# A graph attention layer: TensorE's loop body becomes one head step of 24 equal pairs, the scaling stage moves to VectorE, the score columns move beside W

**Profiler page.** How to read it: one execution, slowest core, us unless ns; L and a number is a source line. 1 busy time by engine, 2 the same in 40 slices (tenths; PEclk the granted TensorE clock), 3 DMA queues, 4 the chain that set the end, 5 groups by cost and what they waited for, 6 DMA issues and landing times.

```text
span 2853.2 us, 101309 instructions
## 1 busy us (share of the span) xinstructions
PE 2453.9 (86%) x37842; PEld 2334.7 (82%) x37842; DVE 2432.1 (85%) x3869; ACT 2280.7 (80%) x2272; POOL 182.2 (6%) x142
## 2 busy tenths in 40 slices
PE   7996008989889989988988989899899899999997
PEld 4553008989889989988988989899899899999997
DVE  4444898999889889888988988998899898889887
ACT  3333339898889889888988988988898898989996
POOL 1221760000000000000000000000000000000000
PEclk9998558999999999999999999999999999999998
DMA  5554467565566555557555575555666564332222
GB/s 173 188 177 150 149 205 206 147 164 155 139 158 215 154 150 156 152 151 221 154 140 155 155 207 162 164 149 147 158 214 155 155 171 121 110 103 85 81 73 76
DMA packets 389994, 438.45 MB, mean 154 GB/s; under 512 B 164721, under 2 KB 337137, under 8 KB 389617
## 3 DMA queue, kind: packets, MB, share of 16 engines
q1 hardware_dynamic: 382704, 407.22, 50.9%
q0 software_dynamic: 6912, 25.17, 2.3%
HBM read 356.25 MB, written 38.34 MB: 138 GB/s over the span
## 4 chain that ended last, share of the span: by engine, by line
PE 30%; issue 21%; ACT 17%; DVE 15%; DVEq 3%; DMA 2%; ACTq 1%; POOL 0%; SPq 0%; POOLq 0%
PE banks L1021 30%; ACT arena L831 15%; DVE arena L884 5%; DVE arena L878 3%; DVE scratch L638 2%; DVE arena L864 2%; DMA arena<-parts_dram 1%; DVEq L878 1%; DVE scratch L672 1%; DVE adj_bytes L638 1%; ACT scratch L839 1%; ACT scratch L840 1%; DVE scratch L914 1%; ACTq L831 1%; DVEq L901 0%
## 5 line engine op out<-in xcount | busy, mean ns | idle before, releaser
L1021 PE MATMUL banks<-arena 128*128 128x130 f16 x36864 | 2209.3, 223 | 353.1 <-DVE arena L884 207.0
L1021 PEld LDWEIGHTS banks<-arena 128*128 128x128 fp8e5 x36864 | 2196.3, 99 | 367.4 <-issue 366.4
L831 ACT ACTIVATE arena<-arena,neg_s 128x1024 int8 (+1 forms) x1968 | 2079.8, 1139 | 273.0 <-DVE arena L884 256.2
L878 DVE SCALAR_TENSOR_TENSOR arena<-arena,pattern 128x512 int32<-128x512 int32 x1152 | 859.4, 746 | 212.3 <-PE banks L1021 188.4
L884 DVE SCALAR_TENSOR_TENSOR arena<-arena 128x512 int32<-128x512 int32 x1152 | 788.4, 684 | 0.0
L864 DVE TENSOR_SCALAR arena<-arena,neg_s 128x1024 uint8 (+1 forms) x336 | 251.9, 750 | 0.0
L466 PE MATMUL banks<-scratch 128*128 128x512 f32 x384 | 208.3, 634 | 0.0
L182 DVE TENSOR_SCALAR mask<-adj_bytes 128x1024 uint8<-128x1024 int32 x285 | 193.9, 687 | 6.3 <-DMA arena<-mask 3.8
L1077 POOL DMA_DIRECT2D out<-scratch x24 | 14.7, 618 | 2339.5 <-DVE scratch L955 2339.4
L901 DVE TENSOR_TENSOR arena<-banks,coef 128x520 f32<-128x520 f32 x192 | 128.5, 695 | 12.9 <-issue 8.0
L463 PEld LDWEIGHTS banks<-scratch 128*128 128x128 f32 x384 | 70.8, 190 | 83.1 <-issue 81.9
(11 more groups left out here) (78 smaller groups left out, 583.3 us busy)
## 6 DMA issues: line engine op xcount, KB each, us to landing
arena<-parts_dram SPq DMA_DIRECT2D x288, 520.0 KB, 4.0
adj_bytes<-in_adj SPq DMA_DIRECT2D x285, 512.0 KB, 4.7
arena<-s1t_dram SPq DMA_DIRECT2D x48, 512.0 KB, 4.1
parts_dram<-scratch SPq DMA_DIRECT2D x16, 1040.0 KB, 5.0
scratch<-in_x SPq DMA_DIRECT2D x24, 512.0 KB, 5.4
scratch<-in_x POOLq DMA_DIRECT2D x24, 512.0 KB, 8.2
out<-scratch POOLq DMA_DIRECT2D x24, 512.0 KB, 6.5
parts_dram<-adj_bytes SPq DMA_DIRECT2D x8, 1040.0 KB, 4.9
```

Of the source, the lines that this page charges most:

```text
L831: nc.scalar.activation(cmps[:, k % RING, :, e], s1b[:, bass.ds(s & 1, 1), :].rearrange("p a n -> p (a n)"), ACT.Sign, bias=neg_s2[:, 2 * k ...
L878: nc.vector.scalar_tensor_tensor(out=b32[:, slot, :], in0=cmp32[:, slot, :], scalar=pattern32[:, bass.ds(k * H + (s & (H - 1)), 1)], in1=a ...
L1021: last = nc.tensor.matmul(bank[t][:, which * HALF:(which + 1) * HALF], of[:, k % RING, t * P:(t + 1) * P, e], parts[:, k // CH, k % CH, e, ...
```

**Starting point.**

| | us |
|---|---|
| median of three runs | 2870.54 |
| the profiled execution, its span | 2854.78, 2853.2 |
| TensorE matmuls / VectorE / ScalarE / GpSimd busy | 2453.9 / 2432.1 / 2280.7 / 182.2 |
| stage 1 after its start, 40 to 280 us: TensorE / VectorE / ScalarE busy | 220.77 / 99.98 / 79.79 |
| stages 2 and 3 in the main, 280 to 430 us: TensorE / VectorE / GpSimd busy | 0.00 / 129.87 / 94.98 |
| 1000 to 1500 us of the main stage: TensorE / VectorE / ScalarE busy | 456.35 / 452.82 / 438.79 |
| 2440 to 2800 us, without adjacency work: TensorE / VectorE / ScalarE busy | 341.12 / 318.86 / 328.68 |
| two steps of the main stage, mean of 18 from 537.07 to 2353.06 us | 100.9 |
| VectorE, one sum of two 128x1040 float32 operands in the main stage (GpSimd idle), mean | 1.235 |

**Task.**

```python
N, D, H, F = 6144, 512, 8, 64          # nodes, features in, heads, features of one head
h0 = maximum(layernorm(x), 0)
h  = einsum('ni,hif->hnf', h0, W)      # float32
s1 = einsum('hnf,hf->hn', h, a1); s2 = einsum('hnf,hf->hn', h, a2)
scores = leaky_relu(s1[:, :, None] + s2[:, None, :], 0.2)
scores = where(adj[None] > 0, scores, -9e15)
att = softmax(scores, -1)
out = elu(transpose(einsum('hnm,hmf->hnf', att, h), (1, 0, 2)).reshape(N, H * F))
return x + out
```

**Change tried.** In stage 1 the 16 score columns are stored beside W: each half of W (256 columns) gets 8 of them, so that one chunk takes two matmuls of 264 columns into two banks in place of one of 16 and one of 512. ScalarE now copies the scores out of PSUM, where VectorE did. In stage 3 GpSimd does nothing any more and VectorE does all scalings and low parts. In the main stage TensorE's loop runs over single steps; its body is 24 pairs written alike, each going through the banks one after the other and each reporting `pair_done` by itself. Before, the first two pairs of a step and the last two were done together, bank by bank, and reported together. After each second bank every pair but for its last bank also reports `banks_done`, of which VectorE waits for those of the last pair.

```diff
+    WIDE = HF // 2 + H
...
-        w_sb, at = carve(scratch, at, (KC, HF), f32, 4)
-        v_sb, at = carve(scratch, at, (KC, 2 * H), f32, 4)
+        w_sb, at = carve(scratch, at, (KC, 2, WIDE), f32, 4)
...
                 def load_w(c):
-                    sp.dma_start(w_sb[:, c, :].rearrange("p (h f) -> p h f", f=F),
-                                 w[:, c * P:(c + 1) * P, :].rearrange("h p f -> p h f")).then_inc(w_loaded[c], 16)
+                    for half in range(2):
+                        sp.dma_start(w_sb[:, c, half, 0:HF // 2].rearrange("p (h f) -> p h f", f=F),
+                                     w[half * (H // 2):(half + 1) * (H // 2), c * P:(c + 1) * P, :].rearrange(
+                                         "h p f -> p h f")).then_inc(w_loaded[c], 16)
...
-                        nc.vector.tensor_reduce(v_sb[:, c, a * H:(a + 1) * H], wa[:, a, :].rearrange(
+                        nc.vector.tensor_reduce(w_sb[:, c, a, HF // 2:WIDE], wa[:, a, :].rearrange(
...
-                        dve.wait_ge(s_psum, n + 1)
-                        nc.vector.tensor_copy(s_all[:, bass.ds(2 * n, 2), :], bank[4][:, 0:4 * H].rearrange(
-                            "p (e a) -> p e a", e=2)).then_inc(s_copied, 1)
...
                     act.wait_ge(h_psum, 4 + 2 * n + e + 1)
-                    nc.scalar.copy(hx[:, bass.ds(2 * n + e, 1), :, 0:F].rearrange("p t h f -> p (t h) f"),
-                                   bank[2 + e][:, :].rearrange("p (h f) -> p h f", f=F)).then_inc(h_copied, 1)
+                    nc.scalar.copy(hx[:, bass.ds(2 * n + e, 1), :, 0:F].rearrange("p t (b h) f -> p (t b) h f", b=2),
+                                   banks[:, 2 + 2 * e:4 + 2 * e, 0:HF // 2].rearrange("p b (h f) -> p b h f", f=F)
+                                   ).then_inc(h_copied, 1)
+                    nc.scalar.copy(s_all[:, bass.ds(2 * n + e, 1), :].rearrange("p t (a h) -> p (t a) h", a=2),
+                                   banks[:, 2 + 2 * e:4 + 2 * e, HF // 2:WIDE]).then_inc(s_copied, 1)
...
-                        pe.wait_ge(s_copied, n + 1)
                         for e in range(2):
-                            pe.wait_ge(h_copied, 2 * n + e + 1)
+                            pe.wait_ge(s_copied, 2 * n + e + 1)
+                            own(nc.tensor, "pe")
                             for c in range(KC):
-                                last_s = nc.tensor.matmul(bank[4][:, e * 2 * H:(e + 1) * 2 * H],
-                                                          hn_t[:, k % 2, c, e, :], v_sb[:, c, :], start=(c == 0),
-                                                          stop=(c == KC - 1), skip_group_check=True)
-                                last = nc.tensor.matmul(bank[2 + e][:, :], hn_t[:, k % 2, c, e, :], w_sb[:, c, :],
-                                                        start=(c == 0), stop=(c == KC - 1))
+                                for half in range(2):
+                                    last = nc.tensor.matmul(bank[2 + 2 * e + half][:, 0:WIDE], hn_t[:, k % 2, c, e, :],
+                                                            w_sb[:, c, half, :], start=(c == 0), stop=(c == KC - 1))
                             last.then_inc(h_psum, 1)
                             if e == 0 and not (final and k == PI - 1):
                                 transposes(*following(i, k))
-                        last_s.then_inc(s_psum, 1)
...
-            def take_low(engine, k, which):
-                of = f_scaled[:, k % 3] if which else e_scaled[:, k % 2]
-                return engine.tensor_tensor(part(k, which, 1), of, part(k, which, 0), ALU.subtract)
-            @block.gpsimd
-            def _(pool):
-                nc.gpsimd.sem_inc(f_low[1], 1)
-                def scale(u, k):
-                    nc.gpsimd.tensor_tensor(f_scaled[:, k % 3], hx[:, bass.ds(2 * u, 2)], factor(fm, u),
-                                            ALU.mult).then_inc(scaled_ready[1], 1)
-                def rounds(i, final):
-                    for k in range(0, PR, 2):
-                        first = PR * i + k
-                        ahead = not (final and k == PR - 2)
-                        n = PR // 2 * i + k // 2
-                        if ahead:
-                            pool.wait_ge(f_low[1], n + 1)
-                            scale(first + 2, k + 2)
-                        pool.wait_ge(high_ready[1], first + 2)
-                        take_low(nc.gpsimd, k + 1, 1).then_inc(f_low[1], 1)
-                        if ahead:
-                            pool.wait_ge(f_low[0], n + 1)
-                            scale(first + 3, k + 3)
-                scale(0, 0)
-                scale(1, 1)
-                with pool.Fori(0, PR_N - 1) as i:
-                    rounds(i, False)
-                rounds(PR_N - 1, True)
             @block.vector
             def _(dve):
                 def scale(u, k):
+                    nc.vector.tensor_tensor(f_scaled[:, k % 3], hx[:, bass.ds(2 * u, 2)], factor(fm, u),
+                                            ALU.mult).then_inc(scaled_ready[1], 1)
                     nc.vector.tensor_tensor(e_scaled[:, k % 2], hx[:, bass.ds(2 * u, 2)], factor(em, u),
                                             ALU.mult).then_inc(scaled_ready[0], 1)
+                def take_low(u, k):
+                    dve.wait_ge(high_ready[1], u + 1)
+                    own(nc.vector, "dve")
+                    nc.vector.tensor_tensor(part(k, 1, 1), f_scaled[:, k % 3], part(k, 1, 0), ALU.subtract).then_inc(
+                        f_low, 1)
+                    dve.wait_ge(high_ready[0], u + 1)
+                    own(nc.vector, "dve")
+                    nc.vector.tensor_tensor(part(k, 0, 1), e_scaled[:, k % 2], part(k, 0, 0), ALU.subtract).then_inc(
+                        e_low, 1)
                 def rounds(i, final):
                     for k in range(PR):
                         u = PR * i + k
-                        dve.wait_ge(high_ready[0], u + 1)
-                        take_low(nc.vector, k, 0).then_inc(e_low, 1)
-                        if k % 2 == 0:
-                            dve.wait_ge(high_ready[1], u + 1)
-                            take_low(nc.vector, k, 1).then_inc(f_low[0], 1)
+                        take_low(u, k)
                         if not (final and k >= PR - 2):
+                            dve.wait_ge(f_low, u + 1)
                             dve.wait_ge(e_low, u + 1)
-                            scale(u + 2, k)
+                            own(nc.vector, "dve")
+                            scale(u + 2, k + 2)
...
-                        dve.wait_ge(banks_done, (BT - 1) * n + 2 * j + 2)
+                        dve.wait_ge(banks_done, (BT // 2 - 1) * (NU * (n + 1) - 1) + j + 1)
...
-            def step(s):
-                def wait_for(g, k):
-                    now = UG * (G * s + g) + k
-                    if k % CH == 0:
-                        pe.wait_ge(parts_ready[k // CH], 16 * (G * s + g + 1))
-                    pe.wait_ge(b_ready, now + 1)
-                    pe.wait_ge(c_ready, RING + now + 1)
-                    own(nc.tensor, "pe")
-                def products(k, e, t, start, stop):
-                    for which, of in enumerate((b8, c8)):
-                        last = nc.tensor.matmul(
-                            bank[t][:, which * HALF:(which + 1) * HALF], of[:, k % RING, t * P:(t + 1) * P, e],
-                            parts[:, k // CH, k % CH, e, which, :], start=start and which == 0,
-                            stop=stop and which == 1, skip_group_check=True)
-                    return last
-                def pairs(g, ks):
-                    for k in ks:
-                        wait_for(g, k)
-                        for e in range(2):
-                            for t in range(BT):
-                                last = products(k, e, t, False, False)
-                        last.then_inc(pair_done, 1)
-                for k in range(FIRST):
-                    wait_for(0, k)
+            def pair(s, g, k, opens):
+                now = UG * (G * s + g) + k
+                if k % CH == 0:
+                    pe.wait_ge(parts_ready[k // CH], 16 * (G * s + g + 1))
+                pe.wait_ge(b_ready, now + 1)
+                pe.wait_ge(c_ready, RING + now + 1)
+                own(nc.tensor, "pe")
                 for t in range(BT):
-                    pe.wait_ge(sums_ready, BT // 2 * s + t // 2 + 1)
-                    own(nc.tensor, "pe")
-                    for k in range(FIRST):
-                        for e in range(2):
-                            last = products(k, e, t, k == 0 and e == 0, False)
-                last.then_inc(pair_done, FIRST)
-                pairs(0, range(FIRST, UG))
-                with pe.Fori(1, G - 1) as g:
-                    pairs(g, range(UG))
-                pairs(G - 1, range(UG - LAST))
-                for k in range(UG - LAST, UG):
```

(51 more changed lines are left out.)

**Predicted.** TensorE and VectorE both nearly full in the main stage (2415 of 2853 us); TensorE bounds stage 1, VectorE is longest in stage 3. +51, +18, -35 and -9 make +25: 2895 us, range 2825 to 2935.

**Outcome.** New time over old: 0.916, so faster.

The kernel takes 2626.24 us after the change (median of four runs, 2622.61 to 2627.63) against 2866.21 us before in the same measurement (2854.54 to 2879.25): a ratio of 0.916, 95% interval 0.9117 to 0.9203. It is faster by 240 us, where 25 us slower was forecast.

What follows compares the result with a forecast made beforehand.

Steps and rivals of the forecast that it cites:

- the price of the jump back: Main stage, TensorE's loop: idle of 5.17 and 6.13 us once in every 1536 matmuls; with slow restart about 7 us a jump.
- +51 us in the steps with adjacency: Main stage: two steps with adjacency go from 100.9 to 103.6 us, over 19 such couples.
- +18 in those without: Main stage: nine steps without adjacency pay 2 us each for the added jumps.
- the 103.6 for two: Main stage with adjacency, us: matmuls of each step 45.3, a jump 5.5, slow restart and other waits 1.
- the slow restart and other waits: Main stage, 1 us a step behind a jump; includes VectorE refilling the ring sooner through single reports.
- the prediction's way to a faster result: Single reports bring steps to 45.3 us, a jump 4.5; main stage costs nothing more: 2815 us; faster by over 0.5% 0.28.
- Stage 1: Bound by TensorE; 16-column passes put beside W save 0.18 us for each of 192 chunks: -35 us.
- The term of the chunk: Stage 1: of a chunk's 1.08 us, two 16-column passes take 0.29; beside W a third of that, saving 0.18.
- Stage 3: VectorE longest; without GpSimd four operations make 5.0 us a unit against about 5.4: -9 us for 24 units.
- The price of an operation without GpSimd: Stage 3, VectorE: 1.25 us each, against means of 2.50 and 1.92 us while GpSimd works.

**Why the prediction was wrong.**

**The main cause.** TensorE's loop body of two steps was too long to stay loaded, and at each of its jumps back it was fetched anew; the body of one step stays loaded, and where one of its jumps could be seen TensorE idled 0.2 us. The measure is the DMA queue that brings instructions: 362 packets and 5.93 MB before, 10 packets and 0.16 MB after. With a body of two steps put back alone the kernel took 2796.74 us in place of 2626.24 and fetched 5.93 MB again; with the old order of the pairs put back alone, in a body of one step, it took 2617.51 us and fetched 0.16 MB. So the length of the body is worth about 170 us of the 240. The main stage as a whole gave 180.6 us of the 232.2 by which the span fell; the other 10 or so have no shown cause (with the whole loop as before, behind the changed stages, the main stage took 11 us less than before the change).

**The step that failed.** The prediction saw the gap of 5 to 6 us once in every 1536 matmuls, read it rightly as the price of the jump back, and then took that price as fixed: 48 jumps in place of 24, so +51 us in the steps with adjacency and +18 in those without. The price hangs on whether the target is still loaded, and with one step in the body it fell to nothing or 0.2 us: the main stage gave 180.6 us where +69 was forecast. That could have been read beforehand: the page of the profile of the kernel before has the row of the instruction queue with 5.93 MB, about 0.24 MB for each of the 24 rounds. No fixed price asks for such a load; a fetch of the body in each round does. For a body of one step that does not stay the forecast was near, though low: with 72 instructions added to the body (semaphore increments that nobody waits for) the kernel takes 2929.7 us, where 2895 was forecast, with a gap of 4.5 to 7.5 us at the head of the steps with adjacency. These take 52.8 us on the mean of 39 (439.62 to 2498.40 us) where 51.8 was forecast, half of the 103.6 for two; the main stage grew by 127 us (2541.4 against 2414.6).

The Trainium skill (Runtime: NRT & Kernel Launch, section Instruction fetch mechanics) says that a taken branch whose target is not in the current window of two pages forces a fetch of the target before execution goes on; the gaps and the packets of the two-step body agree. That the window is two pages of 256 instructions does not fit: the one-step body has 1536 matmuls and weight loads, and was not fetched again. The same section gives blocks of 16 KiB, and the packets agree (5.93 MB by 362 are 16.4 KB).

**What the gap costs beyond its length.** The prediction gave each step a jump of 5.5 us and 1 us for the slow restart and other waits. A jump of the one-step body lengthened by 72 instructions cost just that, 6.5 us. One of the two-step body cost more: 170.5 us over 23 jumps (2796.74 with two equal steps in the body against 2626.24), 7.4 us each. One part is the clock. In the kernel before, over a gap and behind it, granted clock in the third column from the end:

```profile
1036.60:1042.70 6.10, 0.00 (x0) 0.02 (x1) 5.33 (x8) 5.81 (x6) 0.00 (x0) 0.80 1.03 266
1042.70:1045.70 3.00, 2.98 (x28) 3.00 (x29) 0.00 (x0) 1.24 (x2) 0.00 (x0) 0.50 1.01 216
1045.70:1048.30 2.60, 2.60 (x33) 2.48 (x32) 0.00 (x0) 0.00 (x0) 0.00 (x0) 0.74 0.27 59
1048.70:1056.00 7.30, 7.30 (x127) 7.28 (x127) 6.38 (x13) 4.45 (x5) 0.00 (x0) 1.00 0.20 56
```

TensorE comes out of the idle stretch at 0.50, the lower of its two levels (1.2 GHz), with 28 matmuls in 3.00 us, and is back at 1.00 (2.4 GHz) some 5 us later, when 127 take 7.30 us. The other part is VectorE, by its own timeline in the same run:

```profile
1040.72 1.24 DVE L908 TENSOR_TENSOR arena<-arena 128x1040 f32<-128x1040 f32 x1
1049.34 0.75 DVE L878 SCALAR_TENSOR_TENSOR arena<-arena,pattern 128x512 int32<-128x512 int32 x1 [7.38 <-PE banks L1021]
```

VectorE worked on through most of the gap and then stood until TensorE, restarted at half its clock, had given back slots of the ring of four. In the kernel after, VectorE is busy 98.9% of the main stretch with adjacency, so it has next to no slack in which to make up what it loses behind a gap. In all it waited 192.4 us for TensorE in the main stage before and 30.0 after (two lines of its program in each, 188.4 + 4.0 and 8.7 + 21.3 us); the difference is close to what the main stage gained. How much of a jump's price is clock and how much is this wait was not separated.

**The single reports of pairs** (each pair frees its ring slot by itself, where the first two and the last two of a step did so together), which the prediction's way to a faster result counted on, gave nothing: in a body of two steps 2796.74 us with equal pairs and 2791.51 us with grouped ones (one run), in a body of one step 2626.24 and 2617.51 us. They shorten VectorE's longest wait behind a gap (4.5 us with two equal steps in the body, 7.7 with two grouped ones), but spread it and do not reduce it: in all VectorE waited 183.3 us for TensorE in the main stage with equal pairs and 177.9 with grouped ones.

**Stage 1** was forecast at -35 us and gave -29.5 (with stage 2). The term of the chunk was right: 1.08 us became 0.91, 0.17 for 192 chunks is 33 us. What was left out are waits: ScalarE now keeps TensorE waiting up to 1.48 us in about every third unit, 8.6 us in all after the first unit, where it was 2.8 before, and the first unit's rows reach TensorE 2.7 us later (17.43 against 14.78 us). The stage ends by the last adjacency rows: VectorE waits 9.41 us for the transposed tile before them, where it waited 7.26 us for TensorE.

**Stage 3** was forecast at -9 us; from the first scaling to the main stage's first matmul it gave -22.1. The price of an operation without GpSimd was right, 1.234 us against 1.25 forecast; from its first scaling to its last operation VectorE took 119.7 us in place of 138.5. What was left out is the start: GpSimd began 6.8 us after VectorE (290.87 against 284.06 us), and VectorE waited 8.4 us for the parts that hung on it. Without this wait the 24 units gave 10.4 us, near the forecast. The last 3.2 us lie between that operation and the first matmul, and their cause is open. The Trainium skill (SBUF — State Buffer, section Who interferes with whom) says that a VectorE instruction with two inputs in SBUF contends with a GpSimd instruction that reads SBUF; the means of 2.501 and 1.919 us with GpSimd at work and 1.234 without agree.

**What to carry to other kernels.**

Read the instruction queue of the profile before costing a loop. If the bytes it moves are the loop body times its rounds, every jump back is a fetch (here mostly 5 to 6 us of idle TensorE, 6.5 to 7.4 us with the restart and the waits behind it), and here cutting the body below what stays loaded removed all of them, although it doubled the number of jumps. A body that just fits is fragile: 72 instructions more cost 307 us here, so look at that row again after every edit of an unrolled loop.

**What the runs showed of the hardware that was not expected.**

- In these kernels a loop body either stayed whole or was fetched in every round; nothing between was seen. Packets a round, with the 10 of the kernel after taken off: two steps 14.7, one step with 432 semaphore increments added 9.8, one step with 72 of them 8.8, one step 0.
- The limit of what stays loaded lies within 72 instructions. In the kernel with 72 increments TensorE ran 82989 instructions by the trace; without the 1956 matmuls and weight loads of the stages ahead at most 81033 are left for 48 rounds, 1688 each. A body of at most 1688 instructions did not stay, and by the same count the changed kernel's, at most 1616, did. Nothing between was tried, nor where the body starts. The Trainium skill (Runtime: NRT & Kernel Launch, section Instruction fetch mechanics) gives TensorE's instruction memory 2048 instructions. The limit for a loop body lay lower here, and the body with 432 increments, which was expected beyond 2048, has at most 2048 by the same count (100269 instructions).
- Semaphore increments in TensorE's own program cost nothing that could be seen at 3 behind each pair (a matmul stayed at 58.3 ns), and much at 18: TensorE then stood for about 1.9 us before nearly every pair, about 0.1 us for each increment. The profile lays most of these waits to VectorE, which itself waited 2316.6 us for TensorE there; how the wait comes about was not separated.
- The fetch shares the DMA engines with the data: in one gap of the kernel before the DMA share was 1.03 and 266 GB/s were moved. In the last stretch, without adjacency loads, the same gap was 3.93 us in place of 5 to 6. That traffic makes the difference was not tried by itself.
